# Four waits moved in a four-layer attention and expert kernel: weight load, mix, turned maxima, router tables

## The diff under test

Four parts. The key bounce of layer 3 (a transfer out to memory and back, which waits for its own end) goes from the end of the linear attention's transfers to behind the first weight loads of the self-attention. In the self-attention the scores of the next head are split by batch and the mix is put between the two, and VectorE's maxima and its copy of the mix follow that order. In layers 1 and 3 the turned maxima are copied after the group's second exponential. The router's gate column and scaled table are written while the norm's root is taken, layer 3's mean square is worked out from the norm's variance instead of from the tokens, and the router's root precedes the first two weight remainders on GpSimd.

```diff
@@ -765,7 +765,7 @@
             spare = flat(c.l2_kT[:])[:, 0:TT * E * E].rearrange("p (t e f) -> p t e f", t=TT, e=E)
             self.work.update(above=spare)
         self.work.update({n: sb(n, [P, TT, E + 1]) for n in ("weight", "rest")})
-        self.group_top, self.group_rank, self.square = sb("group_top", [P, TT, 4]), sb("group_rank", [P, TT, 4]), sb("square", [P, D])
+        self.group_top, self.group_rank = sb("group_top", [P, TT, 4]), sb("group_rank", [P, TT, 4])
         self.parts = sb("parts", [P, TT, 3, E + 1], BF16)
         self.rw, self.rms = sb("rw", [P, KT, E]), sb("rms", [P, TT])
         scales = name == "l3"
@@ -812,12 +812,26 @@
             self.nc.gpsimd.tensor_tensor(self.rms[:], self.work["ms"][:], self.c.minus_half[:, 0:TT], ALU.pow)\
                 .then_inc(self.rms_ready.sem, 1)
 
+    def tables(self, dve):
+        c, E, V, ms = self.c, self.E, self.nc.vector, self.work["ms"]
+        self.own.up(V.tensor_copy(self.work["weight"][:, :, E:E + 1], self.gate.unsqueeze(2).broadcast_to([P, TT, 1])))
+        if self.name == "l3":
+            for k in range(KT):
+                col = COL["router_scale"] + k
+                V.tensor_scalar(self.rw[:, k, :], c.routers[:, k, self.at:self.at + E], c.cols[:, col:col + 1], None,
+                                ALU.mult).then_inc(self.scaled.sem, 1)
+
+    def mean_square(self, dve, norm):
+        V, own, ms = self.nc.vector, self.own, self.work["ms"]
+        settle(dve, own, V.tensor_tensor(ms[:], norm.moments[:, :, 1], norm.rstd, ALU.mult))
+        settle(dve, own, V.tensor_tensor(ms[:], ms[:], norm.rstd, ALU.mult))
+        V.tensor_scalar(ms[:], ms[:], RMS_EPS, None, ALU.add).then_inc(self.ms_ready.sem, 1)
+
     def vector(self, dve):
         nc, c, E, name, own, at = self.nc, self.c, self.E, self.name, self.own, self.at
         logits, prob, rank, group_masked = (self.work[n] for n in ("logits", "prob", "rank", "group_masked"))
         top, total, inv, ms = (self.work[n] for n in ("top", "total", "inv", "ms"))
         above, weight, rest = (self.work[n] for n in ("above", "weight", "rest"))
-        square = self.square
         centered, expd, group_top, group_rank = self.centered, self.expd, self.group_top, self.group_rank
         parts, rw, rms = self.parts, self.rw, self.rms
         scaled, scored, centred_ready, exped = self.scaled, self.scored, self.centred_ready, self.exped
@@ -834,17 +848,6 @@
             settle(dve, own, V.tensor_tensor(lead, lead, floor, ALU.is_ge))
             settle(dve, own, V.tensor_reduce(out, lead, AX.X, ALU.add))
 
-        settle(dve, own, V.tensor_copy(weight[:, :, E:E + 1], self.gate.unsqueeze(2).broadcast_to([P, TT, 1])))
-        if name == "l3":
-            for k in range(KT):
-                col = COL["router_scale"] + k
-                V.tensor_scalar(rw[:, k, :], c.routers[:, k, at:at + E], c.cols[:, col:col + 1], None, ALU.mult)\
-                    .then_inc(scaled.sem, 1)
-            for t in range(TT):
-                settle(dve, own, V.tensor_tensor_reduce(
-                    out=square[:], in0=c.h[:, t, :], in1=c.h[:, t, :], scale=1.0, scalar=0.0,
-                    op0=ALU.mult, op1=ALU.add, accum_out=ms[:, t:t + 1]))
-            V.tensor_scalar(ms[:], ms[:], 1.0 / D, RMS_EPS, ALU.mult, ALU.add).then_inc(ms_ready.sem, 1)
         dve.wait_ge(scored.sem, scored.at(1))
         if name == "l3":
             dve.wait_ge(rms_ready.sem, rms_ready.at(1))
@@ -1151,10 +1154,10 @@
                     cut(j, j % SLOTS)
             else:
                 norm.gpsimd(pool)
+                router.gpsimd(pool)
                 pool.wait_ge(norm.normed.sem, norm.normed.at(TT))
                 for j in range(2):
                     cut(j, j)
-                router.gpsimd(pool)
                 pool.wait_ge(router.split.sem, router.split.at(1))
                 for j in (2, 3):
                     cut(j, j)
@@ -1211,7 +1214,8 @@
                         decode_step(nc, dve, c, 6 + (j + 1) // 4, (j + 1) % 4)
                     remainder(j)
             else:
-                norm.vector(dve)
+                norm.vector(dve, lambda: router.tables(dve),
+                            (lambda: router.mean_square(dve, norm)) if name == "l3" else None)
                 norm.ready(dve)
                 router.vector(dve)
                 for j in range(2):
@@ -1545,7 +1549,7 @@
                 nc.scalar.activation(probs, scores, ACT.Exp, scale=HD ** -0.5).then_inc(exped.sem, 1)
                 if kt == 0 and n > 0:
                     keep_out(n - 1)
-                if kt == 0 and n // KTILES + 1 < GROUPS:
+                if kt == 1 and n // KTILES + 1 < GROUPS:
                     keep_maxima(n // KTILES + 1)
                 if beside is not None and n >= len(units) - 5 and n < len(units) - 1:
                     beside.sign(act, n - (len(units) - 5))
@@ -1728,7 +1732,6 @@
         def _(sp):
             c.slots_free(sp)
             start_loads(sp)
-            c.l3_context.bounce(sp)
 
         @block.gpsimd
         def _(pool):
@@ -2033,6 +2036,7 @@
             for s in range(2):
                 sp.dma_start(w[:, s, 0:QKV], d["l2a_w"][s, :, 0:QKV]).then_inc(loaded[s].sem, 16)
                 sp.dma_start(w[:, s, QKV:PW], d["l2a_w"][s, :, QKV:PW]).then_inc(wo_loaded[s].sem, 16)
+            c.l3_context.bounce(sp)
             c.slots_free(sp)
             after(sp)
 
@@ -2092,10 +2096,10 @@
                                         (ALL, slot, slice(1024 + k * 256, 1280 + k * 256))), k == 0, k == KT - 1)
                 last.then_inc(v_done.sem, 1)
 
-            def scores(h):
+            def scores(h, batches):
                 pe.wait_ge(q_kept.sem, q_kept.at(h + 1))
                 pe.wait_ge(k_kept.sem, k_kept.at(h + 1))
-                for b in range(B):
+                for b in batches:
                     if not static(h) or h >= 1:
                         pe.wait_ge(exped.sem, exped.at(4 * h - 2 + 2 * b))
                     for half in range(2):
@@ -2157,14 +2161,16 @@
                     values(h + 2, (phase + 2) % 4, h + 2)
                 turn(h)
                 if more:
-                    scores(h + 1)
+                    scores(h + 1, (0,))
                 mix(h, phase, more)
+                if more:
+                    scores(h + 1, (1,))
 
 
             queries(0, 0)
             keys(0, 0)
             values(0, 0, 1)
-            scores(0)
+            scores(0, (0, 1))
             pe.wait_ge(v_kept.sem, v_kept.at(1))
             values(1, 1, 1)
             pe.wait_ge(norm.first_done.sem, norm.first_done.at(TT))
@@ -2265,18 +2271,16 @@
                 dve.wait_ge(k_done.sem, k_done.at(h + 1))
                 V.tensor_copy(kT[:], ps[:, K, :]).then_inc(k_kept.sem, 1)
 
-            def maxima(h):
-                for b in range(B):
-                    dve.wait_ge(scored.sem, scored.at(2 * h + b + 1))
-                    for half in range(2):
-                        at, width = half * P, (half + 1) * P
-                        V.tensor_reduce(top[:, b, half:half + 1], ps[:, SC + b, at:at + width], AX.X, ALU.max)\
-                            .then_inc(topped.sem, 1)
-                for b in range(B):
-                    for half in range(2):
-                        dve.wait_ge(topped.sem, topped.at(4 * h + 2 * b + half + 1))
-                        V.tensor_scalar(bias[:, b, half:half + 1], top[:, b, half:half + 1], -SCALE, None, ALU.mult)\
-                            .then_inc(biased.sem, 1)
+            def maxima(h, b):
+                dve.wait_ge(scored.sem, scored.at(2 * h + b + 1))
+                for half in range(2):
+                    at, width = half * P, (half + 1) * P
+                    V.tensor_reduce(top[:, b, half:half + 1], ps[:, SC + b, at:at + width], AX.X, ALU.max)\
+                        .then_inc(topped.sem, 1)
+                for half in range(2):
+                    dve.wait_ge(topped.sem, topped.at(4 * h + 2 * b + half + 1))
+                    V.tensor_scalar(bias[:, b, half:half + 1], top[:, b, half:half + 1], -SCALE, None, ALU.mult)\
+                        .then_inc(biased.sem, 1)
 
             def normalise(h):
                 for b in range(B):
@@ -2303,9 +2307,10 @@
                 V.tensor_tensor(mix_rest[:], ps[:, Q, :], mix_top[:], ALU.subtract).then_inc(mix_kept.sem, 1)
 
             def step(h, phase, more=True, more_v=True):
-                maxima(h)
+                maxima(h, 0)
                 if not static(h) or h >= 1:
                     keep_mixed(h - 1)
+                maxima(h, 1)
                 if more:
                     keep_k(h + 1)
                 normalise(h)
```

## What the kernel has to compute

```python
# layers 1 and 3: 16 heads of 16 channels against 512 context tokens (layer 1 causal)
x = x + tanh(g_xattn[i]) * attention(layernorm(x), ctx)
# layer 2: linear attention on the context, then in its ffn block a causal self-attention
q, k, v = h @ wq, h @ wk, h @ wv                      # 16 heads of 128 channels
attn = softmax(where(causal, q @ k.T / sqrt(128), -1e9))
x = x + (attn @ v) @ wo
# layers 1 to 3 end in experts; layer 3's router:
h = x * rsqrt(mean(x * x) + 1e-6) * 256 ** -0.5 * router_scale
w, idx = top_k(softmax(h @ gate_w), 2)                # then a weighted sum of the experts' outputs
```

## Where the time went without the edit

| | value |
|---|---|
| median of 3 runs | 832.78 us |
| the profiled execution, and its span | 831.84 us, 830.1 us |
| TensorE busy | 779.9 us (94%) |
| VectorE busy | 521.9 us (63%) |
| ScalarE busy | 314.4 us (38%) |
| GpSimd busy | 245.2 us (30%) |
| chain that ended last | TensorE 69%, VectorE 12%, GpSimd 5%, ScalarE 5%, issue 4%, DMA 3% |
| granted TensorE clock, mean | 0.994 |

### Its profile

The page is one execution under the profiler, slowest core; times in us unless marked ns, Lnnn a source line. Parts: engine busy times, 40 slices in busy tenths (PEclk is TensorE's granted clock), DMA queues, the critical chain, the costliest instruction groups (busy, mean ns, idle before and its releaser), DMA issues.

```text
span 830.1 us, 14185 instructions
## 1 busy us (share of the span) xinstructions
PE 779.9 (94%) x5084; PEld 571.2 (69%) x5084; DVE 521.9 (63%) x1156; ACT 314.4 (38%) x564; POOL 245.2 (30%) x149
## 2 busy tenths in 40 slices
PE   8988999999999999799999998999999989898998
PEld 4666888444578876488888886788886333447886
DVE  5687644677477566355566556875655777467754
ACT  1234443655543232243443333333332455513331
POOL 2614441310044344402222202244341300024441
PEclk9999999999999999899999999999999999999999
DMA  9801666000232104601111001222312000002310
GB/s 329 216 15 43 84 88 76 2 2 2 100 83 89 41 5 87 222 16 52 55 59 51 0 1 57 79 78 93 95 38 77 1 1 2 2 25 77 95 58 26
DMA packets 23140, 52.36 MB, mean 63 GB/s; under 512 B 3251, under 2 KB 7731, under 8 KB 23091
## 3 DMA queue, kind: packets, MB, share of 16 engines
q1 hardware_dynamic: 23091, 51.71, 22.8%
HBM read 49.01 MB, written 2.49 MB: 62 GB/s over the span
## 4 chain that ended last, share of the span: by engine, by line
PE 69%; DVE 12%; POOL 5%; ACT 5%; issue 4%; DMA 3%; SPq 1%; DVEq 0%; ACTq 0%; POOLq 0%
PE ps L1018 20%; PE ps L1029 11%; PE ps L1466 3%; PE ps L2141 3%; PE ps L1415 3%; PE ps L2104 3%; PE ps L2130 3%; PE ps L161 3%; PE ps L2057 2%; PE ps L2058 2%; PE ps L2059 2%; DMA k_stack<-in_fp_s 2%; PE ps L1002 1%; DVE l2a_mix_rest L2303 1%; DVE l2a_mix_top L2301 1%
## 5 line engine op out<-in xcount | busy, mean ns | idle before, releaser
L2184 POOL TENSOR_TENSOR l2a_w_rest<-l2a_w,l2a_w_top 128x1536 fp32r<-128x1536 f32 (+1 forms) x16 | 38.0, 2374 | 132.4 <-ACT l2a_w_top L2210 115.7
L336 POOL TENSOR_TENSOR norm_rstd<-norm_var,minus_half 128x4 f32<-128x4 f32 (+1 forms) x10 | 11.2, 1120 | 207.2 <-DVE norm_var L385 187.2
L1144 POOL TENSOR_TENSOR l2f_w_rest<-slots,l2f_w_top 128x768 fp32r<-128x768 f32 x25 | 47.8, 1916 | 64.9 <-ACT l2f_w_top L1076 54.6
L161 PE MATMUL ps<-zero_bf 128*128 128x512 bf16 x238 | 63.3, 401 | 2.9 <-POOL ones_row L190 2.9
L1576 DVE TENSOR_REDUCE l3x_top<-ps 128x1 f32<-128x512 f32 x64 | 42.5, 689 | 13.2 <-PE ps L1415 13.1
L1576 DVE TENSOR_REDUCE l1x_top<-ps 128x1 f32<-128x384 f32 x64 | 38.4, 622 | 17.9 <-PE ps L1419 17.6
L161 PEld LDWEIGHTS ps<-zero_bf 128*128 128x128 bf16 x238 | 23.3, 102 | 29.4 <-issue 6.6
L2295 DVE COPY l_kT<-ps 128x384 f32<-128x384 f32 x32 | 16.4, 553 | 42.6 <-PE ps L2116 42.6
L1144 POOL TENSOR_TENSOR l0f_w_rest<-slots,l0f_w_top 128x768 fp32r<-128x768 f32 x16 | 31.7, 1985 | 37.7 <-ACT l0f_w_top L1076 36.2
L1144 POOL TENSOR_TENSOR l3f_w_rest<-slots,l3f_w_top 128x768 fp32r<-128x768 f32 x16 | 30.6, 1917 | 38.8 <-ACT l3f_w_top L1076 33.0
L1076 ACT CAST l2f_w_top<-slots 128x768 fp32r<-128x768 f32 x25 | 20.7, 834 | 51.4 <-PE ps L1029 51.4
(11 more groups left out here) (466 smaller groups left out, 2367.3 us busy)
## 6 DMA issues: line engine op xcount, KB each, us to landing
slots<-in_moe_w SPq DMA_DIRECT2D x55, 384.0 KB, 3.1
l2a_w<-in_l2a_w SPq DMA_DIRECT2D x8, 768.0 KB, 4.5
k_stack<-in_fp_w SPq DMA_DIRECT2D x8, 384.0 KB, 12.5
k_stack<-l0x_k_bounce SPq DMA_DIRECT2D x12, 256.0 KB
l2a_w<-in_l2a_w SPq DMA_DIRECT2D x8, 256.0 KB, 3.0
z<-in_fp_s SPq DMA_DIRECT2D x4, 384.0 KB
k_stack<-in_fp_s SPq DMA_DIRECT2D x4, 384.0 KB
l0x_k_bounce<-l0x_k_parts SPq DMA_DIRECT2D x3, 512.0 KB, 4.5
```

The source lines that it names most:

```text
L161: nc.tensor.matmul(c.ps[:, bank, :], c.zero_bf[:, 0:P], c.zero_bf[:], start=True, stop=True, skip_group_check=True)
L1144: nc.gpsimd.tensor_tensor(w_rest[:, slot, :], slots[:, slot, :], w_top[:, slot, :], ALU.subtract)\
L2184: nc.gpsimd.tensor_tensor(w_rest[:, slot, lo:hi], w[:, slot, lo:hi], w_top[:, slot, lo:hi], ALU.subtract).then_inc(cut.sem, 2)
```

## Measured

The kernel now needs 2.6% less time.

| | before | after |
|---|---|---|
| median time | 832.47 us (4 runs) | 811.02 us (4 runs, 810.45 to 811.8) |
| ratio | | 0.9743, 95% interval 0.9724 to 0.9762 |
| span of the profiled execution | 830.1 us | 809.4 us |
| TensorE / VectorE / ScalarE / GpSimd busy | 779.9 / 521.9 / 314.4 / 245.2 us | 773.3 / 517.3 / 318.0 / 245.9 us |
| granted TensorE clock, mean | 0.994 | 0.998 |

The account below looks back on a forecast made before the run. TensorE was taken to bound the kernel, waiting at the four places touched. Savings of 4.9 + 6.0 + 3.0 + 1.2 = 15.1 us off 832.8 gave about 818 us, range 814 to 823.5.

Parts of the forecast that it names:

- self-attention: mix between two scores: Self-attention heads: the projection waits 0.20 us a head for the copied mix; ending the mix earlier saves 3.0 us over 15 heads.
- turned maxima one exponential later: Attention of layers 1 and 3: the second mix's 0.60 us wait goes in twelve groups; 6.5 us, counted as 6.0.
- weights ahead of the bounce: Handover to self-attention: weight loads 8.7 us earlier let the norm's root on GpSimd start sooner, saving 4.9 us.
- router of layer 3: Layer 3's router: scores wait 1.58 us for the scaled table; writing it beside the root saves 1.2 us.
- the later second maxima leave the softmax in time: Self-attention: despite the later second maxima, the softmax is still in time for its transposition; no separate size given.
- The loss in the last group: Last group of each attention: the maxima copy comes an estimated 0.35 us later and holds the transfer; 0.7 us deducted.
- The feared other side: All 14 groups: maxima arrive too late for the next scores, split softmax cancels its gain; about 836 us, slower 0.03.
- a norm held up by the tables: Layer 3's router: writing the scaled table beside the root delays the norm by perhaps 0.4 us.

## Looking back

### Why the prediction was right in its mechanisms and too small in its sum

All four mechanisms acted, and the parts add up: put alone into the kernel before, they take off 7.04, 5.68, 5.66 and 3.35 us, together 21.73, and the whole change takes off 21.45 (832.47 to 811.02 us, ratio 0.9743). Forecast were 15.1 us and 818 us, with a range from 814 us. The main cause of the outcome, and of the miss, is the self-attention: it was put at 3.0 us and gave 7.04. The router gave 2.15 us more than its 1.2.

| part | forecast | measured alone |
|---|---|---|
| self-attention: mix between two scores | 3.0 | 7.04 |
| turned maxima one exponential later | 6.0 | 5.68 |
| weights ahead of the bounce | 4.9 | 5.66 |
| router of layer 3 | 1.2 | 3.35 |

- **Self-attention, the step that failed: 0.20 us a head times 15.** In each head the projection of the head before waits until VectorE has copied the mix (its rounded part and the remainder). The forecast read the cost of this wait off the idle time in front of the projection's first product, 0.20 us. That idle time begins at the modelled end of the product before, which reaches into the time when the next would already run: the last key product is put down as 0.40 us long, and where nothing waits the next product starts 0.24 us after it. Counted from start to start, from the last key product to the projection's second, it was 0.82 us before and 0.35 us after, 0.47 us a head; the time from one head's projection to the next fell from 9.82 to 9.37 us.

  Nor was the wait the same in 15 heads: the row shows it 12 times with 0.20 us, once with 1.51 us, in the last head but one, and once with 0.43 us, in the last. Thirteen steps of 0.45 us give 5.85 us, and the last head but one, whose wait fell to 0.69 us, gives 0.97; the last step is 0.13 us longer. That is 6.7 us, and the new order alone measured 7.04. 15 x 0.47 would give 7.0 as well, but the trace does not hold 15 equal waits. With the old order and the projection's products so sorted that only the last four wait for the mix's remainder, the kernel took 823.51 us instead of 831.52 and the step was 9.36 us, so this stop accounts for the gain without anything else of the new order.

  The Trainium skill says in Perfetto Trace Analysis, under "Identifying the Most-Contended Engine", that pipelined instructions of TensorE look smaller in the trace, so that its busy share is a poor measure of how close it is to its limit. On the busy share the trace agrees: a stage busy for 44.01 of 45 us before gave up 4.6% of its step. That the instructions look smaller these rows do not show: the 0.40 us of the key product are longer than the 0.24 us between starts.
- **That the later second maxima leave the softmax in time** was right: TensorE is busy for 45.00 of 45 us in the heads after.
- **The weights.** Right: the norm's root on GpSimd, which stood behind the weights' remainder, was forecast to start 4.9 us sooner, and measured against the variance it did (from 5.15 us after the variance's last instruction began to 0.24 us with the loads alone moved). What was left out is small: before, TensorE stood 4.40 us for the norm, and the products with zeros behind it ran at a granted clock of 0.53, most of the time at 1.2 GHz, and held the first query up; with the loads alone moved the clock there is 1.00 and another 0.45 us comes off.
- **The turned maxima.** Right in size, and partly by luck. The forecast was twelve groups of 0.6 us, less 0.7 us for a copy that comes later in the last group of each layer. Measured were five steps from copy to copy in each layer: in layer 3 they fell from 7.56 to 6.89 us, 0.67 each; in layer 1, which was not looked at, from 7.64 to 7.21, 0.43 each; the first and the last step hardly changed. The loss in the last group did not come: from the last copy to the transposes behind layer 3's attention it is 16.35 us before and 16.34 after. Not forecast was that groups that are shorter reach the transfer of the maxima: TensorE waits for it in all seven groups of layer 3, 2.6 us in all. The feared other side, maxima that come too late, is real in kind and cost less than the exponential gave.
- **The router.** The forecast took 0.4 us off for a norm held up by the tables, and that did not come: from the start of the variance's last instruction to the start of the normalised input it is 1.29 us before and after. The gate's copy, which the scaled table stood behind, took 1.11 us in its old place, ending with GpSimd's two remainders (749.58 and 749.56), and 0.17 us in the new one, ahead of the root. The Trainium skill, SBUF — State Buffer, "Who interferes with whom", says that a copy of VectorE in a two-port mode and an instruction of GpSimd lock each other out for a whole instruction; the trace agrees, with 1.11 us beside 0.17 for the same copy, and in layers 1 and 2 too the copy before ends 0.02 us behind GpSimd's remainders (231.48 and 231.46, 518.03 and 518.01). That this copy ran in such a mode no run shows.

  With the router's part alone the scores came 1.57 us sooner. The fall of the clock behind them, 0.60 over 4 us and 1.54 us of products at the slower pace, was in the trace and was not read; the forecast put it at nothing. It left the profile of the router's part alone, is in all five profiles without that part (the kernel before and four variants of it) and in neither with it (the router's part alone and the whole change). That this part removes it is borne out by these seven profiles more than by the times, whose interval for it, 1.8 to 3.7 us, begins not far above the 1.57 us of the earlier scores.

What stays open: why the clock falls behind the router of layer 1 or 2 in some profiles and not in others, which cost the changed kernel's profile 1.55 us in layer 2, and by what the router's part keeps it from falling in layer 3.

### What to carry to other kernels

On a pipelined TensorE, take the cost of a wait from start to start between the products around it, with a stretch without the wait beside it, and not from the idle time that the product's row shows: here 0.47 us against 0.20 in a head, and 7.04 us against 3.0 in all. Count, too, how often the wait stands in the trace and with what length, instead of multiplying one row. Where a rounded part and its remainder feed one sum, run the products of the rounded part first and let only the others wait for the remainder: without touching anything else that gave 8.01 us here. On a queue in program order, put what must wait for its own end (the bounce) behind the loads that the next stage begins with, which alone gave 5.66 us here.

### What the runs showed of the hardware that was not expected

A copy of 128 x 4 numbers on VectorE took 1.29, 0.93 and 1.11 us in the three routers before and 0.16 to 0.17 us in each after, moved out of the time in which GpSimd subtracts. And the same program parts met a fall of TensorE's clock at different places from profile to profile: 24 products behind layer 3's router took 7.26 us before, where TensorE had stood 1.58 us ahead of the scores, and 5.72 us with the router's part alone, where it had not. A standing TensorE does not explain all of them: in layer 2 it stood at the same places and for nearly the same times before (0.87, 0.67 and 0.30 us) and after (0.89, 0.67 and 0.29 us), and the clock fell only after. Nor does every fall cost the same: 1.5 us in layers 2 and 3, and 0.5 us in layer 1, where the chain runs over VectorE beside the products.
